# An attention tower on one core: the softmax additions of head 0 in query block 2 move from VectorE to GpSimd

## The chip, the cores and the metric

One NeuronCore of a Trainium2 chip runs the whole program. The metric is the device time of one execution in microseconds (us), the median of three runs. Engines are named as in the profile: PE is TensorE (PEld its weight loads), DVE is VectorE, ACT is ScalarE, POOL is GpSimd, SP is SyncE.

## The reference

2048 token ids give embeddings of 256 columns. One attention layer and one feed-forward network of three cycles follow, each behind a layer norm. What the change touches is the softmax of the attention: 16 heads of 64 columns, causal, over 2048 keys.

```python
scores = jnp.einsum('bihd,bjhd->bhij', q, k) * scale + bias
attn = jax.nn.softmax(scores, axis=-1)
y = jnp.einsum('bhij,bjhd->bihd', attn, v).reshape(B, T, H * D)
return y @ Wproj
```

The kernel does not divide each weight by its row's sum. It adds up the exponentials over all keys beside the product with `v`, and divides the product by that sum at the end of a block of queries.

## The kernel before, in words

The attention takes two heads at a time, so it runs over 8 head pairs. For each pair it walks 40 **steps** (`STEPS`): 512 queries form a block `b` (0 to 3), 128 keys a tile `j`, and block `b` has the key tiles up to its diagonal, 4, 8, 12 and 16 of them. So blocks 0, 1, 2 and 3 are steps 0 to 3, 4 to 11, 12 to 23 and 24 to 39. The last four steps of a block lie on the diagonal, and work on 512, 384, 256 and 128 query columns.

A step does this, for each of the two heads `hd`:

- PE makes the transposed scores of 128 keys and 512 queries in one of three banks of PS (L1091, L1094 on the diagonal, L1096). Between them it makes two more score tiles for the row maxima of later blocks and of the next pair (`max_unit`, L1040), in two other banks. It then does the product with `v` of two steps earlier (L1058). Three steps after a block's end, PE also sums the block's accumulator over its 128 partitions by a product with ones (`misc`, L1070): it waits there for the last addition of both heads of that block, and everything behind it on PE waits with it.
- ACT turns the scores into exponentials (L834) and writes them into `PB`, a ring of ten tiles: five steps of two heads. Before it overwrites a tile it waits until the addition of five steps earlier has read it, for the same head.
- The exponentials are added to `acc[:, b % 2, hd]`, the running sum of that head and block (`add_up`, L406 to L423): a product with ones at a block's first tile (L420), an addition at the others (L423).
- DVE reads the score tiles of the maxima: a plain maximum (L1411) or one with the causal mask (L1408, an instruction with a second one behind it that writes out its accumulator). Both read PSUM. PE may run ahead of these reads by two banks only.

Every engine takes its instructions in the order of the code. DVE does in step k: the two maxima of step k, at three steps a small `negate`, then the addition of step k - 1, then at four steps a block's division (`output`, L1431). POOL does in step k the additions that are its own, head 0 ahead of head 1, and has nothing else in the attention. Who adds is decided by `on_pool`, from a tuple at the top of the file:

```python
POOL_BLOCKS = (1,)

def on_pool(s_, hd):
    return hd == 1 or STEPS[s_][0] in POOL_BLOCKS
```

So before the change POOL adds head 1 everywhere and head 0 in block 1; DVE adds head 0 in blocks 0, 2 and 3. `added` gives the semaphore and the count that stand for one addition. Each engine's additions of one head count on a semaphore of their own (`sums[0]`, `sums_pool_a`, `sums[1]`).

In the last pair there is no next pair whose maxima could be made, so from step 20 on PE and DVE have none.

Of the kernel before, what the change touches and what calls it, by code (L numbers as in the profile page):

```python
# [46 lines left out]

PAIR_OF_8, PAIR_OF_64 = pair_of(8.0), pair_of(64.0)
WST = 4
POOL_BLOCKS = (1,)  # L50


def at_least(eng, sem, value):
# [21 lines left out]
def tower(nc, x, tok_table, op_table, var_table, const_table, struct_table, special_table,  # L75
# [5 lines left out]
    with ctx:  # L81
# [314 lines left out]
        def on_pool(s_, hd):  # L396
            return hd == 1 or STEPS[s_][0] in POOL_BLOCKS

# [1185 lines left out]
```

## Time and profile before

| | |
|---|---|
| three runs | 1079.31, 1078.47, 1078.32 us; median 1078.47 us |
| the profiled execution | 1079.48 us, of which 1077.7 us from its first to its last instruction |
| granted TensorE clock, mean over the span | 0.958 |
| PE busy | 977.3 us (91%) |
| DVE busy | 894.0 us (83%) |
| ACT busy | 669.7 us (62%) |
| POOL busy | 629.8 us (58%) |
| attention, from the first scores to the last addition | 275.5 to 921.3 us |

Busy times are of the whole span. Times of the trace are counted from the span's first instruction. The instructions of the attention repeat with each head pair, so one pair shows the seven that have a next one, and the last pair is read by itself. A row of a timeline gives start, duration, engine, line, operation, output and input; in brackets stands how long the engine sat idle just before, and what ended that. Matmuls are pipelined: the end that a PE row shows lies some 0.16 us behind the moment at which the next one starts.

### The profile page before, as it was taken

What the parts mean: (1) busy time and instruction counts of PE and PEld (TensorE: products, weight loads), DVE (VectorE), ACT (ScalarE), POOL (GpSimd) and SP (SyncE); (2) the same over time, 40 slices, a digit from 0 to 9 for tenths busy, and PEclk for the clock granted to TensorE, in tenths of its full rate; (3) what the DMA queues carried; (4) which work ended last, traced back from release to release, by engine and by line L of the source; (5) the groups of instructions that cost most, each with busy time, mean ns of one, the idle gap of its engine ahead of it and who ended that gap; (6) DMA issues with size and microseconds to landing.
All of it is one profiled execution on the core that took longest, in us unless ns stands there. A gap on an engine that the chain in (4) does not pass through costs nothing.

```text
span 1077.7 us, 21443 instructions
## 1 busy us (share of the span) xinstructions
PE 977.3 (91%) x7705; PEld 582.3 (54%) x7705; DVE 894.0 (83%) x1992; ACT 669.7 (62%) x1139; POOL 629.8 (58%) x541
## 2 busy tenths in 40 slices
PE   2899999917799999999999999999999999898996
PEld 2677777711354454444444454444444445796664
DVE  6788888858589889889889889989989987586798
ACT  4577766720466666666666566666666667556784
POOL 6778894310575675676675675676576587302343
PEclk9899999955799999999999999999999999899997
DMA  4244454455202402401401401501501200100002
GB/s 160 74 147 128 132 162 150 149 147 140 51 16 60 106 16 60 105 16 59 107 16 52 114 16 46 120 16 41 124 16 40 75 2 2 23 2 1 1 1 78
DMA packets 89553, 74.63 MB, mean 69 GB/s; under 512 B 7218, under 2 KB 84808, under 8 KB 89448
## 3 DMA queue, kind: packets, MB, share of 16 engines
q1 hardware_dynamic: 87336, 69.07, 23.1%
q0 software_dynamic: 1536, 2.11, 0.9%
q10 hardware_dynamic: 576, 2.10, 0.5%
q8 instruction: 61, 1.00, 0.4%
q14 instruction: 44, 0.36, 0.1%
HBM read 46.64 MB, written 27.61 MB: 69 GB/s over the span
## 4 chain that ended last, share of the span: by engine, by line
PE 54%; DVE 17%; issue 13%; POOL 9%; ACT 4%; DMA 2%; SPq 0%; DVEq 0%; POOLq 0%; ACTq 0%
PE PS L1058 17%; PE PS L1040 10%; PE PS L1091 8%; PE PS L1096 8%; PE PS L1141 4%; DVE mxp L1411 4%; DVE acc L423 3%; PE PS L1070 3%; POOL KT L642 2%; POOL E L584 2%; PE PS L1169 2%; POOL KW L637 1%; POOL E L577 1%; DMA qT_d<-STQ 1%; POOL E L578 1%
## 5 line engine op out<-in xcount | busy, mean ns | idle before, releaser
L834 ACT ACTIVATE PB<-PS,bts 128x512 f32<-128x512 f32 (+3 forms) x640 | 382.3, 622 | 179.8 <-PE PS L1096 164.6
L423 POOL TENSOR_TENSOR acc<-acc,PB 128x512 f32<-128x512 f32 (+3 forms) x344 | 389.1, 1143 | 156.6 <-ACT PB L834 149.9
L1411 DVE TENSOR_REDUCE mxp<-PS 128x1 f32<-128x512 f32 x384 | 256.7, 684 | 81.1 <-PE PS L1040 80.5
L1058 PE MATMUL PS<-PB,V 128*64 128x512 f32 (+3 forms) x1280 | 287.6, 528 | 0.0
L1040 PE MATMUL PS<-A,BM 128*64 128x512 f16 (+3 forms) x1280 | 233.2, 364 | 28.5 <-DMA BM<-qT_d 11.1
L1091 PE MATMUL PS<-B,A 128*64 128x512 f16 (+3 forms) x1280 | 228.0, 349 | 4.5 <-DMA B<-mrow 4.1
L1096 PE MATMUL PS<-B,A 128*64 128x512 f16 (+3 forms) x1280 | 227.7, 349 | 0.0
L423 DVE TENSOR_TENSOR acc<-acc,PB 128x512 f32<-128x512 f32 (+3 forms) x232 | 187.0, 806 | 6.1 <-ACT PB L834 5.7
L1408 DVE CUSTOM_DVE_ANT_0 PS<-PS,mask_m 128x128 f32<-128x128 f32 (+3 forms) x256 | 124.3, 494 | 8.1 <-issue 8.1
L1091 PEld LDWEIGHTS PS<-B,A 128*64 128x64 f16 x1280 | 76.2, 110 | 97.2 <-issue 57.8
L1040 PEld LDWEIGHTS PS<-A,BM 128*64 128x64 f16 x1280 | 74.0, 111 | 94.0 <-DVE mxp L1411 28.7
L1096 PEld LDWEIGHTS PS<-B,A 128*64 128x64 f16 x1280 | 75.6, 110 | 71.2 <-issue 41.1
L420 POOL TENSOR_TENSOR acc<-PB,ones 128x512 f32<-128x512 f32 x40 | 42.3, 1066 | 109.9 <-ACT PB L834 109.9
L1058 PEld LDWEIGHTS PS<-PB,V 128*64 128x64 f32 x1280 | 86.3, 137 | 34.7 <-issue 0.3
L957 PE MATMUL PS<-wh,XH 128*128 128x512 f32 x192 | 80.9, 421 | 5.7 <-DVE QN L1344 4.2
L957 PE MATMUL PS<-wh,XL 128*128 128x512 f32 x192 | 76.7, 399 | 0.0
L957 PE MATMUL PS<-wl,XH 128*128 128x512 f32 x192 | 76.7, 399 | 0.0
L637 POOL TENSOR_TENSOR KW<-KN,wqk 128x1024 f32<-128x1024 f32 x16 | 38.6, 2411 | 43.6 <-DVE KN L1344 43.4
L1094 PE MATMUL PS<-mask_s,identb 128*64 128x128 bf16 x512 | 58.1, 221 | 0.0
L679 POOL TENSOR_TENSOR TL<-TT,TH 128x512 fp32r<-128x512 f32 x13 | 19.6, 1512 | 59.1 <-ACT TH L879 59.1
L1094 PEld LDWEIGHTS PS<-mask_s,identb 128*64 128x64 bf16 x512 | 30.3, 111 | 42.5 <-issue 32.3
L957 PEld LDWEIGHTS PS<-wh,XH 128*128 128x128 f32 x192 | 37.3, 194 | 13.1 <-issue 4.4
(204 smaller groups left out, 1409.0 us busy)
## 6 DMA issues: line engine op xcount, KB each, us to landing
v_d<-VS SPq DMA_DIRECT2D x16, 512.0 KB, 2.6
qT_d<-STQ SPq DMA_DIRECT2D x8, 1024.0 KB, 6.2
kT_d<-STK SPq DMA_DIRECT2D x8, 1024.0 KB, 9.5
B<-qT_d SPq DMA_DIRECT2D x32, 256.0 KB, 4.8
A<-kT_d SPq DMA_DIRECT2D x32, 256.0 KB, 2.8
V<-v_d SPq DMA_DIRECT2D x32, 256.0 KB, 3.8
A<-kT_d SPq DMA_DIRECT2D x8, 512.0 KB
BM<-qT_d SPq DMA_DIRECT2D x32, 128.0 KB, 5.3
```

Of the source, the lines that this page charges most:

```text
L423: eng.tensor_tensor(dst, dst, src, ALU.add).then_inc(added(iv, k, hd)[0], 1)
L637: g.tensor_tensor(KW[:, :, :], KN[:, :, :], wqk[:, :].rearrange("p (o d) -> p o d", o=1).broadcast_to([P, H, D]), ALU.mult).then_inc(kw_re ...
L834: a.activation(PB[:, unit % P_RING, c0:], s_bank(unit)[:, c0:], ACT.Exp, bias=bts[:, par, hd, s_:s_ + 1], scale=0.125).then_inc(exp_done, 1)
L957: last = pe.matmul(dst[:, ck, :], xs[:, r, half, :], ws[:, half, m, 512 * ck:512 * (ck + 1)], start=k == 0, stop=k == 5)
L1040: last = pe.matmul(dst[lo:lo + D, :], BM[:, hd, q0 + lo:q0 + lo + D], A1[:, r, hd, BLK * c:BLK * c + n], start=True, stop=True)
L1058: last = pe.matmul(o_bank(b)[rows, c0:], V[:, j, rows], PB[:, (2 * k + hd) % P_RING, c0:], start=j == 0, stop=j == block_tiles(b) - 1)
L1091: pe.matmul(dst[lo:lo + D, :], A1[:, par, hd, P * j + lo:P * j + lo + D], B1[:, hd, queries], start=True, stop=False)
L1094: pe.matmul(dst[lo:lo + D, 0:P], identb[:, lo:lo + D], mask_s[:, :], start=False, stop=False)
L1096: last = pe.matmul(dst[lo:lo + D, :], A2[:, hd, P * j + lo:P * j + lo + D], B2[:, hd, queries], start=False, stop=True)
L1141: last = pe.matmul(bank(t % 2)[:, 0:C], xs[:, t % 2, pair, :], ws[:, pair, :], start=k == 0 and pair == 0, stop=k == 2 and pair == NP - 1)
L1408: v.tensor_tensor_reduce(out=src, in0=src, in1=mask_m[:, BLK - n:], scale=1.0, scalar=3 * NEG, op0=ALU.add, op1=ALU.max, accum_out=to).the ...
L1411: v.tensor_reduce(to, src, AX.X, ALU.max).then_inc(mx_read, 1)
```

## The change

The tuple names block 2 as well, so that `on_pool` holds for head 0 there.

```diff
-POOL_BLOCKS = (1,)
+POOL_BLOCKS = (1, 2)
```

That moves 12 additions of each head pair, 96 in all, from DVE's queue to POOL's. Nothing else changes place, and PE, ACT and SP keep their queues; what they wait for is counted on the other semaphore.

On POOL, blocks 1 and 2 and the beginning of block 3 of the first head pair. `acc` is the running sum, `PB` the ring of exponentials; `x2` marks two such instructions in a row. Before:

```order
L420 TENSOR_TENSOR acc<-PB,ones 128x512 x2
L423 TENSOR_TENSOR acc<-acc,PB 128x512 x8
L423 TENSOR_TENSOR acc<-acc,PB 128x384 x2
L423 TENSOR_TENSOR acc<-acc,PB 128x256 x2
L423 TENSOR_TENSOR acc<-acc,PB 128x128 x2
L420 TENSOR_TENSOR acc<-PB,ones 128x512
L423 TENSOR_TENSOR acc<-acc,PB 128x512 x8
L423 TENSOR_TENSOR acc<-acc,PB 128x384
L423 TENSOR_TENSOR acc<-acc,PB 128x256
L423 TENSOR_TENSOR acc<-acc,PB 128x128
L420 TENSOR_TENSOR acc<-PB,ones 128x512
```

Now:

```order
L420 TENSOR_TENSOR acc<-PB,ones 128x512 x2
L423 TENSOR_TENSOR acc<-acc,PB 128x512 x8
L423 TENSOR_TENSOR acc<-acc,PB 128x384 x2
L423 TENSOR_TENSOR acc<-acc,PB 128x256 x2
L423 TENSOR_TENSOR acc<-acc,PB 128x128 x2
L420 TENSOR_TENSOR acc<-PB,ones 128x512 x2
L423 TENSOR_TENSOR acc<-acc,PB 128x512 x16
L423 TENSOR_TENSOR acc<-acc,PB 128x384 x2
L423 TENSOR_TENSOR acc<-acc,PB 128x256 x2
L423 TENSOR_TENSOR acc<-acc,PB 128x128 x2
L420 TENSOR_TENSOR acc<-PB,ones 128x512
```

The first five rows are block 1 and stay; the next five are block 2, where every row now counts twice; the last row is the first addition of block 3.

On DVE, the beginning of block 2 of the same pair. `mxp` are the row maxima, `PS` a bank of PSUM, `mask_m` the causal mask, `carry` a column that is cleared for the masked form, `OT` the attention's output. Before:

```order
L420 TENSOR_TENSOR acc<-PB,ones 128x512
L1411 TENSOR_REDUCE mxp<-PS 128x1 x2
L423 TENSOR_TENSOR acc<-acc,PB 128x512
L1411 TENSOR_REDUCE mxp<-PS 128x1
L1404 MEMSET carry 128x1
L1408 ISA PS,mxp<-PS,mask_m 128x384
L1408 ISA mxp 128x1
L423 TENSOR_TENSOR acc<-acc,PB 128x512
L1411 TENSOR_REDUCE mxp<-PS 128x1 x2
L423 TENSOR_TENSOR acc<-acc,PB 128x512
L1431 TENSOR_TENSOR OT<-PS,R 128x512
```

Now:

```order
L1411 TENSOR_REDUCE mxp<-PS 128x1 x3
L1404 MEMSET carry 128x1
L1408 ISA PS,mxp<-PS,mask_m 128x384
L1408 ISA mxp 128x1
L1411 TENSOR_REDUCE mxp<-PS 128x1 x2
L1431 TENSOR_TENSOR OT<-PS,R 128x512
```

The additions (L420, L423) are gone from between the maxima, and the reads of maxima stand one behind the other.

## Rows read from the trace of the kernel before

**Rows 1.** The page: busy time of each engine, share of the span, count.

```profile
PE 977.3 (91%) x7705; PEld 582.3 (54%) x7705; DVE 894.0 (83%) x1992; ACT 669.7 (62%) x1139; POOL 629.8 (58%) x541
```

**Rows 2.** Windows, fifth pair, blocks 2, 3: length; PE, PEld, DVE, ACT, POOL busy; clock.

```profile
626.81:651.06 24.25, 24.13 (x215) 11.98 (x213) 22.05 (x59) 15.96 (x27) 16.14 (x16) 1.00 0.06 18
651.06:683.48 32.42, 32.41 (x279) 15.82 (x277) 30.50 (x84) 21.50 (x36) 19.35 (x17) 1.00 0.22 66
```

**Rows 3.** Windows: block 2 of the seventh and of the last pair.

```profile
789.70:813.95 24.25, 24.13 (x215) 11.99 (x213) 22.04 (x61) 15.96 (x27) 16.13 (x16) 1.00 0.07 19
871.20:894.48 23.28, 22.98 (x200) 11.09 (x196) 20.87 (x40) 15.72 (x27) 16.69 (x16) 1.00 0.01 2
```

**Rows 4.** Windows: steps 16 to 19, fifth pair; steps 29 to 35, last pair.

```profile
635.11:643.73 8.62, 8.62 (x68) 3.85 (x65) 7.76 (x13) 6.38 (x10) 4.72 (x5) 1.00 0.01 2
902.88:914.93 12.05, 12.05 (x87) 6.19 (x85) 9.31 (x9) 9.46 (x16) 10.19 (x7) 1.00 0.01 1
```

**Rows 5.** Timeline of PE, step 22 of the fifth pair: the one pause of block 2.

```profile
647.68 0.32 PE L1096 MATMUL PS<-B,A 128*64 128x256 f16 x2
648.12 0.35 PE L1040 MATMUL PS<-A,BM 128*64 128x384 f16 x2
...
648.47 0.28 PE L1096 MATMUL PS<-B,A 128*64 128x256 f16 x2
648.58 0.33 PE L1040 MATMUL PS<-A,BM 128*64 128x384 f16 x2
```

**Rows 6.** Timeline of PE's weight loads at the same pause.

```profile
648.12 0.11 PEld L1040 LDWEIGHTS PS<-A,BM 128*64 128x64 f16 x2 [0.33 <-DVE mxp L1408]
```

**Rows 7.** Groups by shape on POOL, 612 to 629 us: block 1 of the fifth pair.

```profile
L423 POOL TENSOR_TENSOR acc<-acc,PB 128x512 f32<-128x512 f32 x8 | 9.9, 1269 | 0.0
L420 POOL TENSOR_TENSOR acc<-PB,ones 128x512 f32<-128x512 f32 x3 | 3.2, 1079 | 3.3 <-ACT PB L834 3.3
L423 POOL TENSOR_TENSOR acc<-acc,PB 128x384 f32<-128x384 f32 x2 | 2.0, 1002 | 0.0
L423 POOL TENSOR_TENSOR acc<-acc,PB 128x256 f32<-128x256 f32 x2 | 1.4, 726 | 0.0
L423 POOL TENSOR_TENSOR acc<-acc,PB 128x128 f32<-128x128 f32 x2 | 0.9, 454 | 0.0
```

**Rows 8.** Timeline of POOL in the same block.

```profile
614.47 13.98 POOL L423 TENSOR_TENSOR acc<-acc,PB 128x512 f32<-128x512 f32 x14
```

**Rows 9.** Groups by shape on POOL, 626.81 to 651.06 us: block 2.

```profile
L423 POOL TENSOR_TENSOR acc<-acc,PB 128x512 f32<-128x512 f32 x8 | 11.4, 1423 | 5.7 <-ACT PB L834 5.5
```

**Rows 10.** Timeline: ACT at the end of block 2, PE at that block's sum.

```profile
649.98 0.75 ACT L834 ACTIVATE PB<-PS,bts 128x128 f32<-128x128 f32 x2 [0.71 <-PE PS L1096]
...
658.08 1.02 PE L1070 MATMUL PS<-acc,ones 128*64 128x512 f32 x4
```

**Rows 11.** Timeline, last pair: POOL's end of block 1, PE's sum of block 2.

```profile
868.68 4.14 POOL L423 TENSOR_TENSOR acc<-acc,PB 128x384 f32<-128x384 f32 x6
...
900.30 1.05 PE L1070 MATMUL PS<-acc,ones 128*64 128x512 f32 x4
```

**Rows 12.** Timeline, last pair, block 3: DVE's first additions, POOL with DVE adding too.

```profile
895.86 0.69 DVE L420 TENSOR_TENSOR acc<-PB,ones 128x512 f32<-128x512 f32 x1 [0.83 <-ACT PB L834]
897.15 0.91 DVE L423 TENSOR_TENSOR acc<-acc,PB 128x512 f32<-128x512 f32 x1 [0.60 <-ACT PB L834]
898.31 1.44 DVE L423 TENSOR_TENSOR acc<-acc,PB 128x512 f32<-128x512 f32 x1 [0.24 <-ACT PB L834]
...
905.29 11.63 POOL L423 TENSOR_TENSOR acc<-acc,PB 128x512 f32<-128x512 f32 x7
```

**Rows 13.** Timeline of all engines at the end of the attention.

```profile
920.89 0.46 POOL L423 TENSOR_TENSOR acc<-acc,PB 128x128 f32<-128x128 f32 x1
...
921.42 1.05 PE L1070 MATMUL PS<-acc,ones 128*64 128x512 f32 x4
...
927.01 0.55 PE L1141 MATMUL PS<-wph,OH 128*128 128x256 f32 x1 [4.54 <-DVE OL L1472]
```

## The prediction

> **What bounds the kernel now.** I read the page first: PE is busy for 91% of the span, DVE for 83%, POOL for 58% [rows 1]. The reader should see that PE is the engine to beat on average, and that POOL has room on average. Both say little about block 2, so I read next the windows by block. In block 2 of a pair PE is busy for 24.13 of 24.25 us, DVE for 22.05 and POOL for 16.14, at a granted clock of 1.00 [rows 2]. Block 2 of the seventh pair is the same to 0.01 us [rows 3], so I let one pair stand for the seven that have a next one. So PE sets the pace of block 2, with one small exception, and VectorE's additions there lie beside PE's work.
>
> The exception is in PE's timeline, at step 22. A score product for a 256-column tile (L1096) starts at 647.68, and the maximum behind it (L1040) at 648.12, 0.44 us later; for the other head in the same step the same two stand 0.11 us apart (648.47 and 648.58) [rows 5]. PE loses 0.33 us. Its weight load names what ended the wait: a masked maximum on DVE, L1408 [rows 6]. DVE was late because it does the additions between the maxima.
>
> **The change, part by part.** It removes 12 additions per pair from DVE, adds the same 12 to POOL, and takes no instruction away.
>
> *DVE, block 2.* The maxima of block 2 now stand without additions between them, so the 0.33 us pause should go; PE then waits for nothing in block 2. The last pair makes no maxima from step 20 on and has no such pause, so seven pairs gain: 7 x 0.33 = 2.3 us. The lower bound is the idle time that the windows show, 24.25 - 24.13 = 0.12 us a pair, or 0.8 us; it counts the modelled ends of matmuls as busy, so I take the timeline's 0.33. The rest of DVE's relief is worth nothing: PE has no other wait on it there. Block 3 keeps its additions, and PE is busy there for 32.41 of 32.42 us [rows 2].
>
> *POOL, blocks 1 and 2, pairs one to seven.* An addition of 512 columns takes POOL 1.27 us when DVE does not add, the smaller ones 1.00, 0.73 and 0.45, a first one 1.08 [rows 7]. The fourteen of block 1 would be 8 x 1.27 + 2 x (1.00 + 0.73 + 0.45) = 14.5 us by themselves and take 13.98 [rows 8], so neighbours overlap by 0.04: 1.23 each for a full one. A full step of two is then 2.46 us. PE's full step is 2.15 us: four of them fill 8.62 us, with PE busy throughout [rows 4]. So POOL falls behind, and the question is whether anybody notices.
>
> POOL ends block 1 at 614.47 + 13.98 = 628.45, which is 1.6 us after PE has begun block 2 [rows 2, 8]. Block 2 is block 1 (2 x 1.04 + 13.98 = 16.1 us) and eight more full additions (8 x 1.23 = 9.8): 25.9 us, done at 654.4. ACT's last exponential of block 2 ends at 649.98 + 0.75 = 650.7 [rows 10], so POOL is 3.7 us late. Two engines could feel that:
>
> - PE waits for the additions at the sum of block 2, which now starts at 658.08 [rows 10]: 3.7 us to spare.
> - ACT may not overwrite a ring tile before the addition of five steps ago. The exponentials of step 24 start after 650.7 and need step 19's additions; POOL's step 20 (2.46), 21 (1.9), 22 (1.4) and 23 (0.8) follow those, so they end at 654.4 - 6.6 = 647.8. Some 3 us to spare.
>
> So for seven pairs the longer queue costs nothing. What hides it is the ring's five steps and the three steps before the sum. POOL's backlog then goes back in block 3, where it has 1.23 us of additions in a full step of 2.15.
>
> Two additions that meet slow each other: with DVE adding too, POOL's full addition takes 1.42 us in block 2 today [rows 9], against 1.27 in block 1 [rows 7]. With DVE's gone from block 2 I take 1.27; at 1.42 the end would be 654.4 + 16 x 0.15 = 656.8, still before 658.08. The Trainium skill (SBUF — State Buffer, "Who interferes with whom") states that a VectorE instruction with two SBUF inputs and a GpSimd instruction that reads SBUF exclude each other for their whole duration, and that VectorE instructions with one such input do not. By that rule the maxima left on DVE cost POOL nothing, and the sum is the one at 1.27.
>
> *The last pair.* There PE has no maxima from step 20 on and its steps are shorter: block 2 takes 23.28 us [rows 3]. POOL ends block 1 at 872.82 [rows 11] and would end block 2 at 898.7. Meanwhile DVE begins to add for block 3, at 895.86, 897.15 and 898.31 [rows 12]. POOL's full additions that meet one of DVE's come every 11.63 us / 7 = 1.68 (the seven of 1.54 with gaps of 0.14, as each waits for the one before of its own head) [rows 12], so a meeting costs 1.68 - 1.23 = 0.45. Three of them: 900.1. PE's sum of block 2 starts at 900.30 today [rows 11], so PE just does not wait, or waits a few tenths.
>
> From there the backlog has nowhere to go. POOL still has all sixteen additions of head 1 in block 3: a first one 1.04 + 0.14, twelve full ones, and 1.00 + 0.73 + 0.45 with gaps, 2.6. A full one takes 1.68 if DVE adds at the same time and 1.27 + 0.14 = 1.41 if not. I take ten and two, as PE's sum halts the exponentials and with them DVE for about a step: 1.18 + 10 x 1.68 + 2 x 1.41 + 2.6 = 23.4, which ends at 923.5. Today POOL's last addition ends at 920.89 + 0.46 = 921.35, PE's last sum starts at 921.42, and the projection at 927.01 follows from that in a chain [rows 13]. So the attention ends 2.1 us later. Bounds: no meetings at all, 1.18 + 12 x 1.41 + 2.6 = 20.7, so 920.8 and no loss; all twelve meet and the small ones too (0.3 more), 24.3, so 924.4 and a loss of 3.0.
>
> *Sum.* -2.3 + 2.1 = -0.2 us against the profiled execution's 1079.48. The runs shown have a median of 1078.47, 1.0 us below it; I put the forecast against that: 1078.3 us. With both terms at their ends it runs from 1078.5 - 2.3 = 1076.2 to 1078.5 - 0.8 + 3.0 = 1080.7.
>
> **The rivals.**
>
> *POOL becomes the bound in every pair (slower).* PE stands at the sum of block 2 until POOL is done. It decides when the backlog grows by 3.7 us more, 0.23 on each of the sixteen full additions, that is from 1.46 us apart on. At the 1.68 of the last pair's tail, POOL would end at 654.4 + 16 x 0.45 = 661.6, and PE would wait 3.5 us in seven pairs; the last pair would end 7.2 us later still: 1078.3 + 24.6 + 7.2 = 1110 us. For it: POOL's full step is longer than PE's. Against it: 1.68 needs DVE's additions, and block 1 shows sixteen in a row without [rows 7, 8]. Chance 0.04.
>
> *The tail is paid and the pause is not won (slightly slower).* DVE's lateness at step 22 has another part that stays, or the meetings are dearer: -0.8 + 3.0, 1080.7 us. For it: the tail's loss rests on POOL's long additions, which the rows show, the gain on one pause of PE. Chance 0.15. The Trainium skill (GPSIMD Engine Reference, "Engine selection") speaks for this side: elementwise work on a tile belongs to VectorE, since GpSimd is about twice as slow with two inputs. The trace agrees on the factor: 1.27 us against VectorE's 0.69 [rows 7, 12]. By a factor of two, an estimate of 1.38 us, block 2 would end 1.8 us later than I have it, still before PE's sum in seven pairs, and the last pair some 3 us later, near 1081.
>
> *The pause is won and the tail is free (slightly faster).* DVE and POOL meet less, and POOL catches up before the end: -2.3, 1076.2 us. For it: PE's wait in the last pair, if any, lets POOL catch up beside it. Against: PE's full step there is 12.05 / 7 = 1.72 us [rows 4], barely over POOL's 1.68. Chance 0.10.
>
> **How the numbers follow.** The forecast, both terms near what I took, has 0.71. A measurement of this kernel can tell about 0.2%, 2.2 us, from no change: 1076.3 to 1080.6. The forecast lies inside it; of the second rival about 0.1 lies above and 0.05 inside, the third straddles its lower edge with most of it outside. Faster 0.10, same 0.75, slower 0.15. The range takes in the ends of both terms and the two near rivals, 1076.0 to 1081.0; it leaves out the first rival and what lies beyond.
>
> **What would show it.** Right: block 2 of a pair at 23.9 us instead of 24.25, with no wait on L1408 at step 22; POOL without a gap through blocks 1 and 2, its last addition of block 2 some 3.7 us behind ACT's last exponential; PE's sum (L1070) at block 2 waiting for nothing in seven pairs; POOL's last addition of the attention some 2 us later relative to the last pair's start. Wrong: a wait of PE for POOL at L1070 in each pair, a wait of ACT for POOL at L834, a lengthened block 3, or an end of the attention that has not moved against the last pair's start.

## The result, and the profile after

The changed kernel takes 1131.98 us (median of four runs, 1131.79 to 1133.44) against 1078.89 before, a ratio of 1.0496 with a 95% interval of 1.0483 to 1.0509. It is 53 us slower, and the forecast of 1078.3 us with its range missed it. The profile page of the changed kernel, first the span and the busy times, then the head of its chain of waits by line, then two groups of its costliest:

```profile
span 1130.0 us, 21443 instructions
PE 996.2 (88%) x7705; PEld 606.3 (54%) x7705; DVE 886.8 (78%) x1896; ACT 670.5 (59%) x1139; POOL 718.2 (64%) x637
...
PE PS L1058 18%; PE PS L1040 10%; PE PS L1091 9%; PE PS L1096 9%; DVE nm L1420 5%; PE PS L1141 4%; DVE mxp L1411 4%; PE PS L1070 2%; POOL KT L642 2%; POOL E L584 1%; PE PS L1169 1%; POOL KW L637 1%; POOL E L577 1%; DMA qT_d<-STQ 1%; PE PS L1094 1%
...
L423 POOL TENSOR_TENSOR acc<-acc,PB 128x512 f32<-128x512 f32 (+3 forms) x432 | 470.8, 1122 | 121.9 <-ACT PB L834 117.0
L1420 DVE TENSOR_SCALAR nm<-nmf 128x8 f16<-128x8 f32 x32 | 59.3, 1876 | 1.1 <-DVE nmf L1417 0.4
```

The 96 additions moved as the change says: DVE has 96 instructions fewer than in [rows 1], POOL 96 more. But DVE's busy time fell by 7.2 us only, and the last row tells why. It belongs to `negate`, a small piece of work between two maxima: L1417 reduces the maxima, and L1420 multiplies the 8 numbers per partition by -0.125 into `nm`. L1420 is now 1876 ns long in the mean and 59.3 us in all, and 5% of the chain that sets the end. Its own view, first of the kernel before and then of the changed one (shortest, median and longest duration in ns):

```profile
L1420 DVE TENSOR_SCALAR nm<-nmf x32: 162/172/873, 270.7 to 890.0; 128x8 f16<-128x8 f32 x32
  PE PS L1044: 1.8, 2
```

```profile
L1420 DVE TENSOR_SCALAR nm<-nmf x32: 163/428/7877, 269.2 to 933.7; 128x8 f16<-128x8 f32 x32
  PE PS L1044: 37.8, 10
```

The second row of each says who waited for it, how long in all (us) and how often: PE's L1044, which transposes `nm`, now waits 37.8 us. All the long ones, 6.12 to 6.33 us in seven pairs and 7.88 in the last, stand at step 20, in block 2. Where the time went by blocks is read from the windows of the fifth pair, blocks 2 and 3, beside [rows 2] (same columns):

```profile
653.17:684.61 31.44, 26.96 (x215) 13.75 (x213) 22.35 (x53) 16.01 (x27) 27.54 (x28) 0.89 0.06 18
684.61:717.07 32.46, 32.44 (x279) 18.08 (x277) 29.36 (x77) 21.53 (x36) 19.15 (x16) 1.00 0.21 62
```

Block 2 takes 31.44 us instead of 24.25; block 3 is as long as before. Over the eight pairs block 2 is longer by 6.54, 6.98, 7.11, 7.18, 7.20, 5.54, 5.96 and 6.79 us, 53.3 in sum, measured from PE's start of a block to its start of the next. That is the whole loss: the spans differ by 52.3. The timeline around step 20 of the fifth pair, for DVE, POOL and PE:

```profile
671.84 0.18 DVE L1417 TENSOR_REDUCE nmf<-mxp 128x8 f32<-128x32 f32 x1
672.06 6.31 DVE L1420 TENSOR_SCALAR nm<-nmf 128x8 f16<-128x8 f32 x1
678.29 0.42 DVE L1408 CUSTOM_DVE_ANT_0 PS<-PS,mask_m 128x256 f32<-128x256 f32 x1
```

```profile
667.80 10.54 POOL L423 TENSOR_TENSOR acc<-acc,PB 128x512 f32<-128x512 f32 x9
679.93 1.58 POOL L423 TENSOR_TENSOR acc<-acc,PB 128x256 f32<-128x256 f32 x2 [1.59 <-ACT PB L834]
```

```profile
673.01 1.02 PE L1058 MATMUL PS<-PB,V 128*64 128x512 f32 x4
678.51 0.29 PE L1044 MATMUL PS<-ident,nm 128*64 128x128 f16 x1 [4.48 <-DVE nm L1420]
```

L1417 takes its usual 0.18 us. L1420 begins at 672.06 and ends at 678.37. POOL's first row is nine additions, one behind the other without a gap, and it ends at 678.34. So L1420 ends 0.03 us after POOL's chain, and not at the end of any addition within it. PE waits 4.48 us for `nm`; DVE's next maximum stands behind L1420 as well.

The chain stops because PE stands. PE waits, so no scores are made; ACT has its last exponential of step 21 done at 673.69; POOL works off what it is behind and goes idle for 1.59 us until the next exponential comes. So PE's wait ends when POOL's backlog is gone, and that is the backlog which the prediction saw grow and priced at nothing: at step 21 POOL was 4.65 us behind ACT.

The wait has a second part. Windows around it (length; busy times; clock):

```profile
672.00:678.50 6.50, 2.03 (x22) 0.94 (x19) 6.46 (x4) 1.11 (x3) 6.34 (x6) 0.94 0.00 1
678.50:684.60 6.10, 6.09 (x41) 3.94 (x43) 3.39 (x17) 1.95 (x5) 2.37 (x4) 0.51 0.07 22
684.60:690.00 5.40, 5.40 (x54) 3.52 (x52) 3.89 (x14) 4.01 (x6) 2.62 (x3) 1.00 0.28 77
```

PE is busy for 2.03 of 6.50 us. In the next 6.10 us it is busy throughout, at a granted clock of 0.51, the lower of its two levels (1.2 instead of 2.4 GHz), and then at 1.00 again. By PE's starts, step 21 takes 6.49 us instead of 1.84, and steps 22 and 23 take 3.41 and 2.68 instead of 2.09 and 1.46: 4.65 for the wait and 2.54 for the clock, together the 7.2 us of this pair. Over the eight pairs step 21 is longer by 4.5 to 5.0 us, 37.4 in sum, and the two steps behind it by 0.9 to 2.6, 15.9 in sum. They lose least in the sixth and seventh pairs, where the clock granted in these two steps was 0.71 and 0.65.

### The profile page after: what moved, and what is told of

It reads as the page before. It is cut to its first block, busy times and chain, and to the rows that moved or that the text cites. A ratio compares the mean times of both kernels' runs of the same rounds, so it can differ in the third digit from the quotient of the medians.

```text
span 1130.0 us, 21443 instructions
## 1 busy us (share of the span) xinstructions
PE 996.2 (88%) x7705; PEld 606.3 (54%) x7705; DVE 886.8 (78%) x1896; ACT 670.5 (59%) x1139; POOL 718.2 (64%) x637
## 4 chain that ended last, share of the span: by engine, by line
PE 57%; DVE 17%; issue 11%; POOL 9%; ACT 3%; DMA 2%; SPq 0%; POOLq 0%; DVEq 0%; ACTq 0%
PE PS L1058 18%; PE PS L1040 10%; PE PS L1091 9%; PE PS L1096 9%; DVE nm L1420 5%; PE PS L1141 4%; DVE mxp L1411 4%; PE PS L1070 2%; POOL KT L642 2%; POOL E L584 1%; PE PS L1169 1%; POOL KW L637 1%; POOL E L577 1%; DMA qT_d<-STQ 1%; PE PS L1094 1%
## 5 line engine op out<-in xcount | busy, mean ns | idle before, releaser
L423 POOL TENSOR_TENSOR acc<-acc,PB 128x512 f32<-128x512 f32 (+3 forms) x432 | 470.8, 1122 | 121.9 <-ACT PB L834 117.0
L834 ACT ACTIVATE PB<-PS,bts 128x512 f32<-128x512 f32 (+3 forms) x640 | 382.8, 622 | 195.1 <-PE PS L1096 182.3
L1058 PE MATMUL PS<-PB,V 128*64 128x512 f32 (+3 forms) x1280 | 299.6, 544 | 0.0
L1040 PE MATMUL PS<-A,BM 128*64 128x512 f16 (+3 forms) x1280 | 243.8, 371 | 27.9 <-DMA BM<-qT_d 11.1
L1091 PE MATMUL PS<-B,A 128*64 128x512 f16 (+3 forms) x1280 | 237.3, 354 | 4.1 <-DMA B<-mrow 4.1
L1096 PE MATMUL PS<-B,A 128*64 128x512 f16 (+3 forms) x1280 | 236.8, 354 | 0.0
L1091 PEld LDWEIGHTS PS<-B,A 128*64 128x64 f16 x1280 | 82.6, 113 | 94.5 <-issue 63.1
L1040 PEld LDWEIGHTS PS<-A,BM 128*64 128x64 f16 x1280 | 79.3, 113 | 89.3 <-DVE mxp L1411 29.2
L423 DVE TENSOR_TENSOR acc<-acc,PB 128x512 f32<-128x512 f32 (+1 forms) x144 | 119.1, 827 | 5.7 <-ACT PB L834 5.7
L1096 PEld LDWEIGHTS PS<-B,A 128*64 128x64 f16 x1280 | 83.1, 113 | 69.8 <-issue 41.8
L420 POOL TENSOR_TENSOR acc<-PB,ones 128x512 f32<-128x512 f32 x48 | 50.4, 1066 | 109.5 <-ACT PB L834 109.5
L1058 PEld LDWEIGHTS PS<-PB,V 128*64 128x64 f32 x1280 | 93.3, 141 | 32.8 <-issue 0.5
L1420 DVE TENSOR_SCALAR nm<-nmf 128x8 f16<-128x8 f32 x32 | 59.3, 1876 | 1.1 <-DVE nmf L1417 0.4
```

The lines of the kernel that those rows point to most:

```text
L420: eng.tensor_tensor(dst, src, ones[:, 0:1].broadcast_to([P, BLK]), ALU.mult).then_inc(added(iv, k, hd)[0], 1)
L423: eng.tensor_tensor(dst, dst, src, ALU.add).then_inc(added(iv, k, hd)[0], 1)
L834: a.activation(PB[:, unit % P_RING, c0:], s_bank(unit)[:, c0:], ACT.Exp, bias=bts[:, par, hd, s_:s_ + 1], scale=0.125).then_inc(exp_done, 1)
L1040: last = pe.matmul(dst[lo:lo + D, :], BM[:, hd, q0 + lo:q0 + lo + D], A1[:, r, hd, BLK * c:BLK * c + n], start=True, stop=True)
L1058: last = pe.matmul(o_bank(b)[rows, c0:], V[:, j, rows], PB[:, (2 * k + hd) % P_RING, c0:], start=j == 0, stop=j == block_tiles(b) - 1)
L1091: pe.matmul(dst[lo:lo + D, :], A1[:, par, hd, P * j + lo:P * j + lo + D], B1[:, hd, queries], start=True, stop=False)
```

## The experiments

Theory from here on, the **lockout**: while POOL adds without a gap, L1420 does not get at what the two engines share, and it stands until the chain ends. Rival, the **backlog**: POOL's long queue itself costs the time (late accumulators, a full ring), and L1420 is only where it shows. Where an expectation speaks of the folded `negate`, the edit of the first experiment is meant. Block lengths below are from PE's start to PE's start, mostly of the fifth pair.

**1. The change without L1420.** L1417 writes `nm` itself, and the factor goes into ACT's copy of the transposed row; POOL's queue stays that of the changed kernel.

```diff
-    return a.activation(mrow[0:n, :], bank(MISC)[0:n, 0:P], ACT.Copy)
+    return a.activation(mrow[0:n, :], bank(MISC)[0:n, 0:P], ACT.Copy, scale=-0.125)
...
-    v.tensor_reduce(nmf[:, i, :, :]..., mxp[:, r, b, :, 0:b + 1], AX.X, ALU.max).then_inc(dv, 1)
-e.wait_ge(dv, links)
-for i in range(len(blocks)):
-    ins = v.tensor_scalar(nm[:, i, :, :]..., nmf[:, i, :, :], -0.125, None, ALU.mult)
+    ins = v.tensor_reduce(nm[:, i, :, :]..., mxp[:, r, b, :, 0:b + 1]..., AX.X, ALU.max)
```

> Theory (lockout): the 6.3 us that L1420 stands on DVE at step 20 are a wait for POOL to leave a gap; with L1420 gone (L1417 writes nm itself, ACT's copy of the row does the factor -0.125) PE finds nm in time, block 2 falls from 31.4 to 23.9-24.3 us, and the whole is 1077 to 1081 us although POOL still has the additions of block 2. Rival (backlog): POOL's longer queue itself holds PE; the additions are the same, so block 2 stays at 31 us and the whole near 1131.

Measured: 1079.26 us (ten runs, 1078.34 to 1080.27) against 1079.17, a ratio of 1.0003 (0.9994 to 1.0013). The 53 us are gone with POOL's queue as long as before: at the end of block 2 it is 3.79 us behind ACT. The backlog rival falls. Windows of the fifth pair, blocks 2 and 3:

```profile
625.00:648.90 23.90, 23.90 (x216) 12.17 (x214) 15.44 (x53) 15.92 (x27) 23.90 (x23) 1.00 0.06 17
648.90:681.70 32.80, 32.64 (x281) 16.68 (x279) 31.18 (x77) 21.55 (x36) 22.72 (x22) 1.00 0.22 66
```

PE and POOL are both busy for all 23.90 us of block 2. Block 3 is 0.4 us longer than in [rows 2].

**2. The same edit on the kernel before** (block 2 stays with DVE), so that the two differ by the moved additions alone.

```diff
-POOL_BLOCKS = (1, 2)
+POOL_BLOCKS = (1,)
```

> The same edit of L1420 with the additions as before the change (block 1 alone on POOL). Both theories: 1076 to 1079 us, block 2 at 23.9 to 24.3. The difference between this run and the last one is what moving the additions does without L1420: my forecast said -0.2 us, a win of 2.3 in seven pairs and a loss of 2.1 at the end of the last.

Measured: 1077.69 us (ten runs), ratio 0.9990 (0.9980 to 0.9999). Its windows:

```profile
624.70:648.90 24.20, 24.16 (x215) 11.95 (x213) 22.03 (x60) 15.97 (x27) 16.08 (x16) 1.00 0.06 17
648.90:681.30 32.40, 32.38 (x279) 15.86 (x277) 30.51 (x82) 21.52 (x36) 19.36 (x17) 1.00 0.22 67
```

With L1420's lockout away, moving the additions costs 1079.26 - 1077.69 = 1.6 us (1.7 between the spans; the two ratios' intervals overlap, so its size is good to a microsecond or so). It comes apart by blocks: block 2 takes 23.84 instead of 24.18, 0.34 us less, in seven pairs; block 3 takes 32.81 instead of 32.43, 0.38 more (0.22 in the first pair); and the last sum of the attention (L1070; the start of its fourth and last product) comes 77.05 us after the last pair's start instead of 75.41, 1.6 later. The loss of block 3 is one place, its fourth step. DVE and PE's weight loads in the first kernel of this section, then in the second:

```profile
652.17 1.80 DVE L420 TENSOR_TENSOR acc<-PB,ones 128x512 f32<-128x512 f32 x1
...
654.63 0.11 PEld L1040 LDWEIGHTS PS<-A,BM 128*64 128x64 f16 x2 [0.63 <-DVE mxp L1411]
```

```profile
652.16 0.69 DVE L420 TENSOR_TENSOR acc<-PB,ones 128x512 f32<-128x512 f32 x1
...
654.10 0.11 PEld L1040 LDWEIGHTS PS<-A,BM 128*64 128x64 f16 x2
```

DVE's first addition of block 3 meets POOL, which is still adding for block 2, and takes 1.80 us instead of 0.69. The maximum behind it is late, and PE's product for the next one waits for it. It is the pause of step 22 [rows 5, 6] over again, one block later.

The tail is the same meeting, only longer. In the last pair of the first kernel, DVE's first addition of block 3 and PE's last sums:

```profile
893.85 4.26 DVE L420 TENSOR_TENSOR acc<-PB,ones 128x512 f32<-128x512 f32 x1 [7.38 <-ACT PB L834]
...
921.01 1.08 PE L1070 MATMUL PS<-acc,ones 128*64 128x512 f32 x4 [1.41 <-DVE acc L423]
```

The addition takes 4.26 us instead of 0.69 [rows 12], and the last one to be waited for is now DVE's, which ends 76.42 us after the pair's start, 0.15 after POOL's. In between, both engines' full additions follow each other every 1.68 us, against 1.72 for a full step of PE in this pair, so the delay is hardly worked off before the end.

**3. One gap in POOL's chain.** The changed kernel, with POOL held at step 20 until `nm` is there; nothing is taken out.

```diff
+if k % NSTEP == 20:
+    e.wait_ge(nm_ready, iv * 6 + 3 * (k // NSTEP) + 3)
```

> The changed kernel, but POOL waits for nm ahead of its additions of step 20, so that its chain has one gap there. Theory (lockout): L1420 gets in at that gap, its bar falls from 6.3 to about 2 us (from 672.1 to the end of step 19's additions, 674.0), PE's wait at L1044 goes or falls under 0.5 us, the whole is 1078 to 1086 us. Rival (backlog): a wait more on POOL makes it later still, 1131 us or more.

Measured: 1081.71 us (six runs), ratio 1.0025 (1.0013 to 1.0037). L1420 in the fifth pair:

```profile
645.40 1.94 DVE L1422 TENSOR_SCALAR nm<-nmf 128x8 f16<-128x8 f32 x1
```

(two lines of code more, so its number is L1422.) It takes 1.80 to 1.98 us in seven pairs, 3.49 in the last. A wait put into POOL's queue gives back 50 of 53 us: it is the absence of a gap that costs, not the length of the queue. What stays is mostly the tail: the last sum comes 77.55 us after the last pair's start, against 75.47 in the kernel before.

**4. Which instructions of DVE are locked out, in block 1.** The kernel before, with one more small DVE instruction per pair at step 6, on 8 columns, another kind in each pair.

```diff
+if s_ == 6:
+    probe(2 * iv + par)
```

> The kernel before with one small DVE instruction more in each pair at step 6, in the middle of block 1, where POOL's chain has no gap until step 11; it writes a tile of its own. Per pair: tensor_scalar f32 to f16, tensor_scalar f32 to f32, copy, tensor_tensor of two SBUF inputs, tensor_reduce, memset, reciprocal, tensor_scalar to f16 again. Theory (lockout): the first and the last take over 5 us, to the end of POOL's chain; tensor_reduce and memset take under 0.3 us; if two SBUF inputs are enough the fourth is locked out too. Rival (all DVE work is slowed by POOL): all eight take about as long. Third view (only the strided f16 output is slow): the f32 ones take under 0.3.

Measured: 1080.45 us in one run. The eight took 1.25 (`tensor_scalar` into f16), 0.42 (`tensor_scalar` in f32), 0.43 (a copy), 0.42 (an addition of two inputs), 0.17 (`tensor_reduce`), 0.07 (a memset), 0.19 (a reciprocal) and 0.43 (the first kind again). The expected lockouts of several microseconds did not come: POOL's fourteen additions of block 1 stand in a chain too, and yet the first four kinds (and the first again) waited only for the end of the addition under way. The other three kinds don't wait at all. So a chain without a gap is not enough by itself; this miss asked for the next two.

**5. The same eight at step 16 of block 2, in the changed kernel.**

```diff
+if s_ == 16:
+    probe(2 * iv + par)
```

> The changed kernel with the eight small DVE instructions of the probe, one per pair, at step 16 of block 2, where POOL's additions follow one another with more overlap than in block 1 (0.05 to 0.07 us in the changed kernel, 0.03 to 0.04 at the probes of block 1 that got in after one addition). Theory (a chain that overlaps more leaves no gap at all): the tensor_scalars, the copy and the two-input tensor_tensor stand from step 16 to the end of POOL's chain, over 5 us each; reduce, memset and reciprocal take under 0.3. Rival (only L1420 is special, by its strided f16 tile of 4 by 2): all eight take at most 1.3 us as in block 1, and L1420 alone stands for 6 us.

Measured: 1136.64 us in one run. Here the four kinds are locked out, whatever their type or number of inputs: three of them as the trace shows them,

```profile
L1435 DVE TENSOR_SCALAR pout<-pin x1: 6753/6753/6753, 398.4 to 398.4; 128x8 f32<-128x8 f32 x1
L1437 DVE COPY pout<-pin x1: 6741/6741/6741, 487.7 to 487.7; 128x8 f32<-128x8 f32 x1
L1439 DVE TENSOR_TENSOR pout<-pin x1: 6726/6726/6726, 576.7 to 576.7; 128x8 f32<-128x8 f32 x1
L1441 DVE TENSOR_REDUCE pout<-pin x1: 174/174/174, 665.6 to 665.6; 128x8 f32<-128x32 f32 x1
```

and `tensor_scalar` into f16 in the last pair with 6.74. In the first pair that kind got in after 0.44. Reduction, memset (0.07) and reciprocal (0.19) pass. Where the added instruction had been locked out, and so had drained POOL's chain, L1420 four steps later took 0.78 us (0.59 in the last pair); where it had not, 6.13 to 6.36. The lockout follows the chain and not L1420's place.

**6. Another order within POOL's chain.** The changed kernel, but in block 2 POOL takes two steps at a time: head 0 of both, then head 1 of both. As an addition waits for the one before it of its own head, that leaves 0.14 us at every second boundary, with as much work as before.

```diff
+if STEPS[k % NSTEP][0] == 2:
+    if k % 2 == 1:
+        for hd in range(2):
+            add_up(e, g, iv, k - 1, hd)
+            add_up(e, g, iv, k, hd)
+    continue
```

> The changed kernel, but in block 2 POOL takes two steps at a time: head 0 of both, then head 1 of both. Nothing is waited for that was not before, but every second addition now follows one of its own head, behind a gap of 0.14 us. Theory (lockout by a chain without gaps): L1420 gets in at the first such gap, its bar is at most 2.6 us, PE's wait for nm falls from 4.5 to under 1 us, and the whole is 1079 to 1087 us. Rival (POOL's queue is too long): the same additions and 0.14 us more at every second one, so 1131 us or more.

Measured: 1078.61 us (eight runs), ratio 0.9999 (0.9988 to 1.0009).

```profile
643.09 1.18 DVE L1426 TENSOR_SCALAR nm<-nmf 128x8 f16<-128x8 f32 x1
```

L1420 (here L1426) takes 1.0 to 1.2 us in seven pairs, 1.30 in the last. Reordering alone gives back all of the 53 us, a little more than expected, but "as before" is a balance of two changes. From the first pair's start to the last pair's it takes 565.96 us, 4.96 less than the kernel before, with block 2 at 23.84 instead of 24.25 and block 3 at 32.09 instead of 32.42; and the last sum comes 79.74 us after the last pair's start instead of 75.47, 4.3 later. No run here has this order without that tail. In the fifth pair L1420 got in where two additions overlap by 0.04 us, one addition behind a pause, so the pause itself is not where it enters.

**7. The additions of block 0 in place of those of block 2,** with the folded `negate`.

```diff
-POOL_BLOCKS = (1, 2)
+POOL_BLOCKS = (0, 1)
```

> L1420 folded away as in fold12, and POOL has head 0 of blocks 0 and 1, DVE that of blocks 2 and 3. PE waits in blocks 0 and 1 of the kernel before for 0.5 and 0.7 us a pair by the windows, mostly for DVE's maxima; without DVE's additions of block 0 that should go: 8 x 0.9 to 8 x 1.4 us less than fold1, 1066 to 1071 us, if POOL's short block 0 (four steps, under 7 us of additions in 8.2) costs nothing. Rival (DVE's last additions of block 3 get locked out by POOL's chain that now starts one block earlier): PE or ACT waits there, 1077 us or more.

Measured: 1065.26 us (four runs, 1063.56 to 1066.05) against 1078.34, ratio 0.9875 (0.9858 to 0.9891). It is faster than both kernels, and 0.7 us below the expected range. Windows of the fifth pair, blocks 0 and 1, and the same of experiment 2:

```profile
593.60:601.00 7.40, 7.40 (x88) 4.38 (x86) 6.60 (x19) 4.19 (x8) 5.93 (x9) 1.00 0.34 93
601.00:616.60 15.60, 15.60 (x151) 7.82 (x149) 10.35 (x26) 11.48 (x21) 13.85 (x13) 1.00 0.53 104
```

```profile
600.00:608.20 8.20, 7.66 (x86) 4.40 (x84) 7.95 (x22) 4.19 (x8) 3.56 (x5) 1.00 0.42 109
608.20:624.70 16.50, 15.66 (x151) 7.87 (x149) 11.43 (x28) 11.48 (x21) 14.36 (x13) 1.00 0.43 87
```

There PE did idle (0.54 and 0.84 us in these two blocks) because DVE was late with maxima, and POOL was busy for 3.56 of 8.20 us. Now PE is busy throughout, and each block is some 0.85 us shorter, 1.7 us a pair; the spans differ by 13.5.

**8. The tail by itself.** Experiment 1, with head 0 of block 2 back on DVE in the last pair alone.

```diff
-def on_pool(s_, hd):
-    return hd == 1 or STEPS[s_][0] in POOL_BLOCKS
+def on_pool(s_, hd, pair=0):
+    return hd == 1 or STEPS[s_][0] in (POOL_BLOCKS if pair < NP - 1 else POOL_BLOCKS[:1])
```

> fold12, but in the last pair head 0 of block 2 stays on DVE. My forecast's loss at the end of the attention was 2.1 us, and in fold12's trace POOL's last addition ends 2.3 us after ACT's last exponential against 0.5 in fold1. If the tail is what the moved additions of the last pair cost, this run is 1.5 to 2.1 us faster than fold12, that is 1077.2 to 1077.8, about fold1's time; if the loss lies in the other pairs, it stays at 1079.3.

Measured: 1077.78 us (ten runs), ratio 0.9990 (0.9980 to 0.9999) against 1.0003 of experiment 1: some 1.4 us won, a little less than expected, with intervals that overlap. The trace is clearer: PE's last sum stands 75.42 us after the last pair's start, where experiment 1 has 77.05 and experiment 2 75.41. The whole tail comes from these twelve additions.

## Why the prediction was wrong

**The step that failed** is the one on DVE in block 2: "PE then waits for nothing in block 2". It rests on a count of DVE's work that had only additions and maxima in it. `negate` was not priced, though its last instruction feeds PE within block 2 and reads and writes SBUF while POOL adds. In its place the changed kernel has a wait of PE for `nm` at step 21, 4.48 us in the fifth pair, and block 2 grew by 5.5 to 7.2 us a pair where it was to shrink by 0.33. The kernel before already showed a trace of it: L1420 stood 0.76 or 0.77 us at this step in six of eight pairs, against a median of 0.17, and the prediction makes no use of that.

```profile
646.29 0.77 DVE L1420 TENSOR_SCALAR nm<-nmf 128x8 f16<-128x8 f32 x1
```

**The step behind it** is the use of the rule on the shared port. "By that rule the maxima left on DVE cost POOL nothing" holds; but I asked only what DVE costs POOL, and only of the instructions with two inputs. The prediction's sentence on the Trainium skill left out a condition: that section exempts a VectorE instruction with at most one SBUF input only while it is outside the modes that use both pairs of ports. The Trainium skill (SBUF — State Buffer, "Who interferes with whom") also states that copies, casts and `tensor_scalar` can use both pairs of ports, if their operands meet certain conditions, that whichever engine issues first then holds the shared pair for its whole instruction while the other blocks fully, and that `tensor_reduce` never contends on this chip. The trace agrees on the kinds: copy and `tensor_scalar` stood 6.7 us in experiment 5, `tensor_reduce` 0.17. It differs on the size: by one instruction of POOL's, an estimate, L1420 would take at most an addition's 1.27 us and its own 0.17 [rows 7], and it took 6.31. The measurement decides: here, in block 2, DVE waits for a chain.

**"For seven pairs the longer queue costs nothing"** fails with it. The additions were as late as forecast (3.8 us behind ACT at the end of block 2 in experiment 1, 3.7 predicted), the ring and PE's sum did not feel it, and the meetings were rare. But the gapless chain is what locks DVE out, and the backlog is how long it lasts. Before, POOL's own additions in block 2 had 5.7 us of idle time before them [rows 9]; with those gaps L1420 stood 0.77 us.

**The small terms, with L1420 gone** (experiments 1 and 2). The pause of PE at step 22: -0.34 us a pair, -0.33 predicted. The tail: +1.6 us, +2.1 predicted; but POOL's queue of head 1, on which that sum was made, was not what ended last: DVE's additions were. "POOL's backlog then goes back in block 3" was right, but not free: DVE's first addition there is held up by the backlog, and PE loses 0.38 us a pair, which eats the pause that was won. That is the mirror image of the meetings I had counted: I let DVE slow POOL there, and POOL slowed DVE. So with L1420 out of the way the change costs 1.6 us where I had -0.2, near the forecast of no change.

**The rivals.** "POOL becomes the bound in every pair" came nearest (1110 us, a loss of 32 where 53 were measured), and it had a wait in every pair, but by another mechanism and in another place: PE waiting for POOL at L1070, in block 3. That did not happen in the seven pairs, as block 3 is as long as before. What I listed as showing the forecast wrong (waits at L1070 and at L834, a longer block 3, an end that has not moved) did not name L1044 either.

**What stays open** is at which boundary of POOL's chain a waiting DVE instruction gets in. Neither of two simple accounts holds. It is not that neighbours of the chain overlap: in block 2 of the changed kernel DVE got in at none of them, but in experiment 5's first pair, in experiment 4, and in block 1 of the changed kernel itself (where L1420 took 0.68 us) it got in at boundaries that overlap by 0.03 to 0.06 us. It is not that the next addition is ready by then: in experiment 6 it had been ready for over a microsecond. What the instructions named here have in common is only this: each got in at the first boundary it met or, if it missed that one, not before POOL's next pause or the end of its chain. In experiment 3 that was the pause put in, at the second boundary (the third in the last pair); in experiment 6 L1420 got in at the first boundary, and in the last pair at the second, which has a pause. Whether in experiment 6 the pauses do that, or the order of the heads, is not settled.

## What to carry to other kernels

Before moving work to GpSimd, list every VectorE instruction that reads SBUF beside it, the tiny ones first, and ask who waits for each: an instruction of 0.17 us on the path to TensorE cost 53 us here, where moving 96 additions was to bring 2.3. An engine that ran without a gap held up its neighbour here, and its backlog was the length of the wait; a gap, another order within the queue or a form of the small instruction that is not held up took that wait away or most of it. And give the engine with room the work of the stage where the bound really waits: the same kind of move for block 0, where PE idled, brought 1.2% together with the folded `negate`.

## What the runs showed of the hardware

- A VectorE `tensor_scalar` of 8 elements per partition stood 6.1 to 7.9 us behind a gapless chain of GpSimd additions in block 2, and so did a copy (6.74) and a two-input addition (6.73); `tensor_reduce` (0.17), memset (0.07) and reciprocal (0.19) in the same place did not. In block 1's chain the first three kinds got in after 0.42 to 1.25 us.
- One wait in GpSimd's queue cut that to 1.9 us (3.5 in the last pair), and an order of its additions that leaves pauses of 0.14 us to 1.2 us (1.3).
- A VectorE addition of 128x512 that met GpSimd's chain took 1.80 us, in the last pair 4.26, instead of 0.69.
- TensorE's clock fell to its lower level after some 4.5 us without work, and 0.51 was granted through 6.10 us of full work behind it in the fifth pair: 2.5 us on top of the wait's 4.65.
